# Two-layer transformer kernel: order of the maxima steps, one angle table for layer 1, key rows by a second queue, side jobs between the halves of a step

## What was changed

The maxima steps of a unit are taken in the order that fits the width of the exponential step at the same position; the lead grows from 5 positions to 6. Side jobs are spread so that heavy ones do not share a position, many of them run between the two halves of a position, and the two halves of the feed-forward output are separate jobs. Layer 1 has no angle computation for each of its four blocks: one table of 128 partitions by 512 is computed early, in pieces, and a selecting matmul and two ScalarE copies spread it for each block. The angles of the blocks of layer 0 are cut in three pieces too. For the first two blocks the split of k is shared by VectorE and ScalarE and its rows are loaded by ScalarE's queue, beside SyncE's; the ones are written first and the weights are loaded later. The binarisation of the weights is shared with ScalarE and cut into three jobs. There are two gate buffers instead of one.

```diff
...
-LEAD = 5
+LEAD = 6
 LAG = 2
+TURN = 2
 PRSTEPS = 3
-GATES = 1
+GATES = 2
...
+BY_ACT = {("ks", 0, 0), ("ks", 0, 1)}
 FIXED = {
-    -1: [("stats", 0, 0), ("angle", 0, 0), ("norm", 0, 0, 0), ("sin", 0, 0), ("xt", 0, 0, 0), ("angle", 0, 1),
-         ("cos", 0, 0), ("q", 0, 0), ("k", 0, 0), ("qs", 0, 0), ("ks", 0, 0), ("v", 0, 0), ("kload", 0, 0),
-         ("qload", 0, 0), ("sin", 0, 1), ("cos", 0, 1), ("stats", 0, 1), ("norm", 0, 1, 0), ("angle", 0, 2),
-         ("angle", 0, 3)],
-    0: [("xt", 0, 1, 0)],
-    1: [("q", 0, 1), ("qs", 0, 1), ("qload", 0, 1)],
-    3: [("k", 0, 1), ("ks", 0, 1), ("kload", 0, 1)],
-    4: [("v", 0, 1), ("sin", 0, 2), ("sin", 0, 3)],
...
+    0: [("q", 0, 1), ("angle", 0, 2, 2), ("qs", 0, 1)],
+    1: [("k", 0, 1), ("ks", 0, 1), ("kload", 0, 1, 0, 1, 2), ("wload",), ("angle", 0, 3, 0)],
+    2: [("v", 0, 1), ("angle", 0, 3, 1)],
+    3: [("angle", 0, 3, 2)],
+    4: [("sin", 0, 2), ("sin", 0, 3), ("angle", 1, 0, 0)],
+    5: [("angle", 1, 0, 1)],
+    6: [("angle", 1, 0, 2)],
+    7: [("sin", 1, 0)],
+    8: [("cos", 0, 2), ("norm", 0, 2, 0)],
+    11: [("cos", 0, 3)],
     12: [("xt", 0, 2, 0)],
-    13: [("q", 0, 2), ("qs", 0, 2), ("qload", 0, 2)],
-    15: [("k", 0, 2), ("ks", 0, 2), ("kload", 0, 2)],
-    16: [("v", 0, 2)],
-    17: [("stats", 0, 3), ("norm", 0, 3, 0)],
-    18: [("wprep",)],
-    20: [("xt", 0, 3, 0)],
-    21: [("q", 0, 3), ("qs", 0, 3), ("qload", 0, 3), ("turn", 0), ("turn", 1)],
-    23: [("k", 0, 3), ("ks", 0, 3), ("kload", 0, 3)],
-    24: [("v", 0, 3)],
...
-    26: [("turn", 4), ("turn", 5)],
-    40: [("angle", 1, 0)],
-    43: [("angle", 1, 1)],
-    46: [("angle", 1, 2)],
-    49: [("angle", 1, 3)],
-    53: [("sin", 1, 0)],
-    55: [("cos", 1, 0), ("cos", 1, 1)],
-    57: [("cos", 1, 2), ("cos", 1, 3)],
...
+    18: [("cos", 1, 0)],
+    19: [("turn", 0)],
+    20: [("sign",), ("bin", 0)],
+    22: [("bin", 1)],
+    23: [("deq",)],
+    24: [("norm", 0, 3, 0)],
+    25: [("turn", 1)],
+    27: [("turn", 2)],
+    28: [("xt", 0, 3, 0)],
+    30: [("q", 0, 3), ("qs", 0, 3)],
+    32: [("k", 0, 3), ("ks", 0, 3)],
+    33: [("v", 0, 3)],
+    36: [("turn", 3)],
+    38: [("turn", 4)],
+    40: [("turn", 5)],
 }
-E_REST = {54}
...
+    def put(p, *jobs):
+
+        while p in heavy:
+            p += 1
+        heavy.add(p)
+        if any(job[0] in M_REST for job in jobs):
+            m_rest.add(p)
+        side[p] += jobs
+        return p
...
-        if mi < last:
-            m_at[p] = STEPS[mi]
-            n, t = STEPS[mi]
-            mi += 1
...
+        width = BLK
         if ei < last and p not in rest:
             n, t = STEPS[ei]
             if n in m_end and p >= m_end[n] + LEAD:
                 e_at[p] = STEPS[ei]
-                pv_at[p + LAG] = STEPS[ei]
...
+                width = BLK - exp_step(n, t)[1]
+        if todo_m and p not in m_rest:
+
+            n, left = todo_m[0]
+            t = min(left, key=lambda t: (abs(max_step(n, t)[2] - width), t))
+            left.remove(t)
+            m_at[p] = (n, t)
+            if not left:
+                todo_m.pop(0)
+                m_end[n] = p
+                side[p].append(("msplit", n))
+                side[p + TURN].append(("maxt", n))
+        if p in e_at:
+            n, t = e_at[p]
+            pv_at[p + LAG] = e_at[p]
+            ei += 1
+            if t == UNIT_END[n]:
+                l, b, g = UNITS[n]
+                side[p + LAG].append(("keep", n))
+                side[p + LAG + 1].append(("out", n))
+                if g == NG - 1:
+                    e_end[l, b] = p
+                    q = put(p + LAG + 2, ("at", l, b))
...
+def side_jobs(p, early):
+    return [job for job in SIDE[p] if (job[0] in EARLY and p >= 0) == early]
...
+        TAB = sb("angle_table", [P, 2, BLK], FP32)
+        SEL = sb("row_select", [P, P], FP32)
...
+        def angles(eng, link, job):
+
+            l, b = job[1:3]
+            parts = range(3) if job in TURNED_BY_DVE else job[3:]
+            k, th = angle_rows(l, b)
...
-            for c in (c1, c2, c3):
-                if ("angle", l, b) in BY_DVE:
+
+            def less(c):
+                if job in TURNED_BY_DVE:
                     link(eng.scalar_tensor_tensor(out=th, in0=k, scalar=-c, in1=th, op0=ALU.mult, op1=ALU.add))
                 else:
-                    link(eng.tensor_scalar(TURNS[:, :], k, -c, 0.0, ALU.mult, ALU.add))
-                    link(eng.tensor_tensor(th, th, TURNS[:, :], ALU.add))
-            eng.tensor_scalar(th, th, 3.1415925, -3.1415925, ALU.min, ALU.max).then_inc(angle_ready[l, b], 1)
...
+            if 0 in parts:
...
+            if 1 in parts:
+                less(c1)
+                less(c2)
+            if 2 in parts:
+                less(c3)
+                eng.tensor_scalar(th, th, 3.1415925, -3.1415925, ALU.min, ALU.max).then_inc(angle_ready[l, b], 1)
...
+        def load_rows(eng, kind, dst, which, term_of, done, parts=(0, 1, 2)):
+
+            no = TERM_NO[kind][(kind,) + which]
+            for term in parts:
+                eng.wait_ge(terms[kind], 3 * no + term + 1)
+                for n in range(PARTS):
+                    if term_of[n] == term:
+                        for e in range(2):
+                            at = HALF * e + DH * n
+                            eng.dma_start(dst[at:at + DH, :, :], SPL[kind][HALF * e:HALF * (e + 1), term, :])\
+                              .then_inc(done, 16)
...
+            def load_weights():
+                for n, w in enumerate((w_q, w_k, w_v, w_o1)):
+                    sp.dma_start(WRAW[:, n, :], w).then_inc(ld_w, 16)
+                sp.dma_start(WO0[:, :], w_o0).then_inc(ld_w, 16)
...
+            def spread(job):
+
+                b = job[1]
+                pe.wait_ge(freq_ready, 3)
+                pe.wait_ge(sin_ready[1, 0], 2)
+                pe.wait_ge(cos_ready[1, 0], 1)
+                rows = slice(32 * b, 32 * (b + 1))
+                for n in range(2):
+                    pe.matmul(PS[:, e_bank(E_USE[job] + n), :], SEL[rows, :], TAB[rows, n, :], start=True, stop=True)\
+                      .then_inc(e_full, 1)
 
...
                     if m_now and (turn == 0 or not max_merged(*m_now)):
                         maxima(*m_now, (0, 1) if max_merged(*m_now) else (turn,))
+                    if turn == 0:
+                        for job in side_jobs(p, True):
+                            side_job(job)
                     if pv_now:
                         product(*pv_now, turn)
...
+            def split_with_act(job):
+
+                kind, l, b = job
+                no, i = TERM_NO[kind][job], HALFWAY[job]
+                t, s = T12[kind], SPL[kind]
+                dve.wait_ge(m_read, M_USE[kind[0], l, b] + 1)
+                dve.tensor_tensor(t[:, 0, :], t[:, 0, :], t[:, 1, :], ALU.add).then_inc(halfway, 1)
+                dve.wait_ge(terms[kind], 3 * no + 1)
+                dve.tensor_tensor(t[:, 1, :], t[:, 0, :], s[:, 0, :], ALU.subtract).then_inc(halfway, 1)
+                dve.wait_ge(terms[kind], 3 * no + 2)
+                dve.tensor_tensor(s[:, 2, :], t[:, 1, :], s[:, 1, :], ALU.subtract).then_inc(terms[kind], 1)
...
+            def round_terms(job):
+                kind, l, b = job
+                no, i = TERM_NO[kind][job], HALFWAY[job]
+                t, s = T12[kind], SPL[kind]
+                if no >= 1:
+                    before = previous(TERM_NO[kind], job)
+                    act.wait_ge(k_loaded[before[1:]], 16 * 2 * PARTS)
+                for n in range(2):
+                    act.wait_ge(halfway, 2 * i + n + 1)
+                    act.activation(s[:, n, :], t[:, n, :], ACT.Copy).then_inc(terms[kind], 1)
...
+            def keep_table(job):
+                b = job[1]
+                act.wait_ge(m_read, M_USE["k", 0, b] + 1)
+                for n in range(2):
+                    use = E_USE[job] + n
+                    act.wait_ge(e_full, use + 1)
+                    act.activation(CS[:, b, n, :], PS[:, E_BANK0 + use % E_BANKS, :], ACT.Copy).then_inc(e_read, 1)
...
+                    if p in E_AT and (turn == 0 or not exp_merged(*E_AT[p])):
+                        exps(*E_AT[p], turn)
+                    for job in side_jobs(p, turn == 0):
+                        side_job(job)
 
 
...
-            def binarise():
+            def dequantise():
                 pool.wait_ge(ld_w, 16 * 10)
                 for w in (WGT[:, :], WUT[:, :], WDT[:, :, :].rearrange("p c n -> p (c n)")):
                     link(pool.tensor_scalar(w, w.bitcast(I32), float(np.float32(1.0 / 127.0)), 0.0, ALU.mult, ALU.add))
...
+            def binarise(n):
+
+                pool.wait_ge(alpha_ready, n + 1)
+                pool.wait_ge(signs_ready, n + 1)
+                c, red = ((C0, P), (1, HID0))[n]
+                w = W2T[:, :, :].rearrange("p c n -> p (c n)") if n else W1T[:, :]
+                al, g = AL[:, n, 0:c], HT[:, n, :]
```

(130 more changed lines are left out.)

555 lines of the change are left out of this document (257 added, 298 removed).

## What the kernel has to compute

```python
x = x + _L0_attn_ref(_layernorm(x), w_qkv, w_o, log_scale)    # 16 heads of 8, causal, rotated by inv_freq * exp(log_scale)
x = x + _L0_ffn_ref(_layernorm(x), w1, b1, w2, b2)            # binarised weights, 512 hidden, gelu
x = x + _L1_attn_ref(_layernorm(x), W_q, W_k, W_v, W_o)       # 16 heads of 8, causal, one set of angles for all heads
x = x + _L1_ffn_ref(_layernorm(x), w_gate, w_up, w_down)      # weights / 127, 384 hidden, silu(gate) * up
# attention: softmax over causal(rotate(q) @ rotate(k).T / sqrt(8)) @ v
```

## Where the time went without the edit

| | |
|---|---|
| time, median of 3 | 1165.52 us (1156.34 to 1171.76) |
| the profiled execution | 1163.72 us, span 1161.9 us |
| TensorE (PE) busy | 975.2 us, 84% |
| VectorE (DVE) busy | 744.8 us, 64% |
| ScalarE (ACT) busy | 691.4 us, 60% |
| GpSimd (POOL) busy | 348.1 us, 30% |
| granted TensorE clock, mean | 0.882 |

### Its profile

One profiled execution on the slowest core, in us unless ns is written; L12 is line 12 of the kernel. 1 busy time (PEld: TensorE's weight loads), 2 busy tenths in 40 slices (PEclk: granted clock), 3 DMA queues, 4 the chain that ended last, 5 costly groups with the idle time before them and its releaser, 6 DMA issues. The chain is left out here.

```text
span 1161.9 us, 21715 instructions
## 1 busy us (share of the span) xinstructions
PE 975.2 (84%) x8805; PEld 360.6 (31%) x8805; DVE 744.8 (64%) x893; ACT 691.4 (60%) x1331; POOL 348.1 (30%) x542
## 2 busy tenths in 40 slices
PE   2249558967898899889999988999999899999784
PEld 1113123412234223242223334334332332333342
DVE  9136437646665768957888857885899668762111
ACT  2014215637465578565888845775788658779551
POOL 5845762397352401224001132312111100110411
PEclk9567678867798979899999988998999889999888
DMA  4240221000040400002000100400000000000000
GB/s 107 50 55 17 40 32 25 2 1 1 1 56 2 55 1 2 2 1 29 2 2 2 27 4 2 56 2 10 1 2 2 2 10 2 1 3 2 1 10 10
DMA packets 22027, 18.25 MB, mean 16 GB/s; under 512 B 2664, under 2 KB 21800, under 8 KB 21928
## 3 DMA queue, kind: packets, MB, share of 16 engines
q1 hardware_dynamic: 21112, 16.79, 9.3%
q10 hardware_dynamic: 816, 0.08, 0.1%
HBM read 2.76 MB, written 1.05 MB: 3 GB/s over the span
## 5 line engine op out<-in xcount | busy, mean ns | idle before, releaser
L907 ACT ACTIVATE probs<-ps 128x512 f32<-128x512 f32 (+2 forms) x1152 | 587.1, 573 | 273.9 <-PE ps L570 261.6
L778 DVE TENSOR_REDUCE max_parts<-ps 128x2 f32<-128x1024 f32 (+1 forms) x512 | 582.2, 1183 | 129.0 <-PE ps L551 65.6
L596 PE MATMUL ps<-probs,v_cols 128*32 128x256 f32 (+1 forms) x4864 | 375.4, 387 | 49.6 <-POOL probs L1074 42.9
L547 PE MATMUL ps<-k_rows,q_rows 48*128 48x512 bf16 (+3 forms) x832 | 170.3, 380 | 42.0 <-DMA q_rows<-qs_terms 30.4
L1074 POOL TENSOR_SCALAR_AFFINE_SELECT probs<-probs 128x512 f32<-128x512 f32 x128 | 81.3, 640 | 395.6 <-ACT probs L907 395.3
L570 PE MATMUL ps<-q_rows,k_rows 50*128 50x512 bf16 (+3 forms) x832 | 169.4, 374 | 26.8 <-issue 10.2
L596 PEld LDWEIGHTS ps<-probs,v_cols 128*32 128x32 f32 x4864 | 102.2, 111 | 218.6 <-issue 148.5
L771 DVE TENSOR_REDUCE max_parts<-ps 128x4 f32<-128x512 f32 x64 | 61.1, 955 | 100.2 <-PE ps L551 99.8
L570 PE MATMUL ps<-q_rows,k_rows_early 50*128 50x512 bf16 (+1 forms) x448 | 95.3, 369 | 7.8 <-ACT probs L907 6.0
L570 PEld LDWEIGHTS ps<-q_rows,k_rows 50*128 50x128 bf16 x832 | 44.4, 94 | 178.4 <-ACT probs L907 121.6
L547 PE MATMUL ps<-k_rows_early,q_rows 48*128 48x512 bf16 (+2 forms) x448 | 89.7, 367 | 5.2 <-DVE max_parts L778 2.9
(11 more groups left out here) (150 smaller groups left out, 715.2 us busy)
## 6 DMA issues: line engine op xcount, KB each, us to landing
q_rows<-qs_terms SPq DMA_DIRECT2D x96, 64.0 KB
k_rows<-ks_terms SPq DMA_DIRECT2D x72, 64.0 KB
k_rows_early<-ks_terms SPq DMA_DIRECT2D x24, 64.0 KB
x_res<-in_L_attn_x SPq DMA_DIRECT2D x4, 256.0 KB, 6.0
q_rows<-neg_max_rows SPq DMA_DIRECT2D x64, 4.0 KB
out_x<-x_res SPq DMA_DIRECT2D x4, 256.0 KB, 2.3
w_t<-in_L_ffn_w SPq DMA_DIRECT2D x2, 256.0 KB, 6.6
w_qkv_raw<-in_L_attn_w_qkv SPq DMA_DIRECT2D x1, 192.0 KB, 4.2
```

Source lines behind the costliest of these rows:

```text
L547: last = pe.matmul(PS[:, bank + e, at:at + w], Q[rows, b, 2 * g + pair, P * q:P * (q + 1)], k[rows, 2 * g + pair, 0:w], start=True, stop=( ...
L596: last = pe.matmul(PS[32 * j:32 * (j + 1), O_BANK, q0 + lo:q0 + hi], VX[:, l, kt, v:v + 32], PR[:, s, at + lo:at + hi], start=(kt == 0 and ...
L778: dve.tensor_reduce(MX[:, c, q, 2 * pair:2 * pair + 2], PS[:, 2 * (use % 2):2 * (use % 2) + 2, 0:w], AX.X, ALU.max).then_inc(m_read, 1)
L907: act.activation(PR[:, slot + i, 0:w_all], PS[:, E_BANK0 + use % E_BANKS, 0:w_all], ACT.Exp, scale=SCALE)\
```

## Timing with the edit

Faster: a run takes 7.5% less time than it did.

| | before | after |
|---|---|---|
| median | 1164.02 us | 1076.22 us (1073.14 to 1081.32, 4 runs) |
| ratio of the times | | 0.925, 95% interval 0.918 to 0.932 |
| span of the profiled execution | 1161.9 us | 1074.1 us |
| granted TensorE clock, mean | 0.882 | 0.92 |

The kernel became 88 us faster. Busy times first, from the page of the kernel after. VectorE and ScalarE do the same work as before (744.8 and 691.4 us there), GpSimd 62 us less. TensorE has the same matmuls but is busy for 938.9 instead of 975.2 us, at the higher clock; its idle time fell from 186.7 to 135.2 us. So about 36 of the 88 us are shorter busy time and 52 us are waits that went.

What follows compares the result with a forecast made beforehand. Bounds: TensorE's waits for first rows and GpSimd's late masks, GpSimd's angle tables with a low clock in 240:300, VectorE in wide stretches. Gains less 4 us given back sum to 83 us: 1165.5 - 83 = 1082.5; range 1040 to 1128.

Steps and rivals of the forecast that it cites:

- the terms for the start: At the start: 12 us off TensorE's 30.4 us wait for first query rows, and 13 us back in 60:90.
- 12 us off the first wait for rows by a second queue: Start: key rows by a second queue, ones first and weights later, take 12 us off TensorE's 30.4 us wait.
- 13 us from the stretch 60:90: 60:90, TensorE working 13.23 of 30 us: GpSimd angles ahead of the first maxima split, cut and moved, give back 13 us.
- 28 us of mask waits and 12 us of clock for GpSimd: One angle table and weights in pieces save 28 of 42.9 us mask waits; TensorE's 0.67 clock in 240:300 rises, 12 us.
- 15 us for the matched widths: Wide stretches: matching wins only VectorE's idle time, 2.15 us in 60, about 15 us over the span with shorter units.
- a term of 4 us: The lead of 6, the eight spreading copies and the rounding on ScalarE give back 4 us of the gain.
- 7 us for halved side jobs and gate buffers: Halved side jobs and two gate buffers together: 7 us gained.
- The way to a slower kernel that the prediction named: Short narrow steps: TensorE awaits masks some 2 us in each of 32 units, clock falls; slower by over 2%: 0.04.
- the step from there to 1195: Mask waits, the clock falling as in 240:300 and spread-out side jobs delaying layer 1 would end near 1195 us.

## Review

### Why the prediction was right, though its terms were not

The forecast was 1082 us (1040 to 1128); measured were 1076.22 us, from 1164.02. That the sum of 83 us came so near to 88 is luck in good part: the terms for the start were over-priced by some 20 us, and the order of the maxima and the lead were under-priced by more.

**The main cause.** The largest part of the 88 us is the order of the maxima steps by width together with the longer lead and the later turn of the maxima (TensorE's transposing of what GpSimd has split). With both undone the kernel took 1127.82 us, 52 us more. With lead and turn undone alone it took 1092.36, with the order undone alone 1106.57. The two act in different ways. Undoing lead and turn gave TensorE 15 us more idle time, and its waits for GpSimd's split of the maxima rose from 3.2 to 21.1 us. Undoing the order gave it 26 us more busy time for the same matmuls and 4 us more idle time; in one stretch of 110 us its clock was 0.92 instead of 1.00.

The second part is GpSimd: with its weight and angle arithmetic left out of the kernel before, that took 1130.06 us, 37 us less than the kernel before beside it (ratio 0.968). The kernel after without order, lead and turn has a ratio of 0.969. The totals meet, but the ways to them do not: that kernel is 13 us ahead at the end of layer 0, block 0 (147.4 against 160.1 us) and 5 us behind at the last unit. The parts were priced in different kernels, and they do not simply add, as the table shows.

| | natural order | widths matched |
|---|---|---|
| before, GpSimd work left out, lead 5 | 1130.06 | 1123.96 |
| after, lead 5 | 1127.82 | 1092.36 |

The match is worth 35 us in the kernel after and nothing that can be measured in the kernel before with GpSimd relieved (ratios 0.966 and 0.968). Putting the side jobs behind both halves of a position again cost 11 to 14 us with the widths matched. Whether that, or the spacing of the heavy jobs, is what makes the match pay was not shown, as neither was undone in the natural order. Of the 37 us gained between 105 and 180 us, leaving out the weights gives 18, and undoing the order, the lead and the turn takes back 2; what makes the other 17 or so (the spacing of jobs, the work moved behind this point, the split of k shared with ScalarE) stays open. The two gate buffers and the single angle table were not tried alone.

**Point by point.** The prediction took 12 us off the first wait for rows by a second queue. It got 2: the first maxima matmul began at 50.65 us before and at 48.60 us after. The timelines say why; first the kernel before, then after (start, time of issue, queue):

```profile
23.59 8.04 SPq L481 DMA_DIRECT2D k_rows<-ks_terms  x12
...
36.46 10.63 SPq L481 DMA_DIRECT2D q_rows<-qs_terms  x12
```

```profile
23.74 7.93 SPq L519 DMA_DIRECT2D q_rows<-qs_terms  x12
27.79 8.97 ACTq L519 DMA_DIRECT2D k_rows<-ks_terms  x12
```

The second copies were issued 8.7 us sooner, and landed 2 us sooner. The last of them was issued by 36.8 us, and TensorE waited on until 48.6. In 20:50 the transfers moved 53 GB/s with two queues, in 20:51 before 58 GB/s with one. So what set the landing here was the transfers, not their issue. The Trainium skill says the same in "DMA: Bandwidth & Descriptors", section "Issuing engines are not separate DMA queues": copies started by different engines run on the same 16 DMA engines, and more issuers save only the issue time. By that, the two queues could win no more than the issue, and the trace agrees.

It took 13 us from the stretch 60:90, for angles that GpSimd had ahead of the first split of the maxima. The first unit's output came only 3.4 us sooner, and 2 of these are the first wait. The reading was wrong. In the kernel before GpSimd's angles end at 56.7 us. What then stands ahead of the first split at 68.8 us are the splits of q and k of the second block:

```profile
56.07 0.61 POOL L419 TENSOR_SCALAR cos_sin<-cos_sin 128x512 f32<-128x512 f32 x1
...
68.79 0.20 POOL L1061 CAST neg_max_bf<-neg_max 128x16 bf16<-128x16 f32 x1
```

The first split comes at 69.4 us in the kernel after, no sooner. The long stand of TensorE in that stretch, 10.2 us up to 85.65, lies behind copies. The maxima rows were issued at 75.24 us, behind twelve copies of key rows in the same queue, and in 78:84 no engine worked while the transfers went on:

```profile
75.24 1.35 SPq L505 DMA_DIRECT2D q_rows<-neg_max_rows  x2
```

```profile
78.00:84.00 6.00, 0.00 (x0) 0.00 (x0) 0.00 (x0) 0.00 (x0) 0.00 (x0) 0.50 0.56 63
```

In the kernel after the same copies are issued at 74.80 us, and TensorE stands 6.5 us up to 82.36. The start as a whole was over-priced by some 20 us.

It took 28 us of mask waits and 12 us of clock for GpSimd. That term came near: 40 forecast, 37 measured with the work left out of the kernel before. In the kernel after the waits for masks are down from 42.9 to 2.0 us, and the clock in 240:300 is 0.89 instead of 0.67. Its reason was half right. With 32 us of such work put back into the new order the kernel took 1081.68 us, 5 to 9 us more and not clear of the spread. So it is not the amount of GpSimd work alone: it costs where masks stand behind it.

It took 15 us for the matched widths, from a bound: VectorE idled 2.15 of 60 us in 840:900. This step failed in size. That window is one of the fullest of the kernel; in 772:876, which overlaps it, VectorE idled 19 of 104 us. Nor do the 15 us come out of the row, whose share would be 42 us over the whole span. In the kernel after, undoing the match cost 27 to 30 us, with 25 us more of VectorE's waits. Alone on the kernel before it brought 12.5 us, close to the forecast, but not for the forecast's reason: VectorE's waits before maxima steps behind the first 110 us did not fall (176 and 184 us).

It booked the longer lead as a cost, in a term of 4 us with the copies that spread the angle table. This step had the wrong sign. With the lead of 5 and the early turn back the kernel took 16 us more, in the natural order 21 us more. The wait behind it stood in the trace of the kernel before, 20.9 us of TensorE for GpSimd's split of the maxima, and the sum had no term for it; it is 3.2 us in the kernel after. It took 7 us for halved side jobs and gate buffers; the halves alone gave 11 to 14.

The way to a slower kernel that the prediction named, that short steps would leave TensorE waiting for masks in every unit, did not come: TensorE waits 2.0 us for masks in the kernel after, and 14.6 us when the side jobs go behind the halves. Its price was not worked out in full either: 32 units at 2 us are 64 us on 1082, and the step from there to 1195 had no terms.

### What to carry to other kernels

A bound on the gain of a reordering must be read over the whole stretch where it acts, short units and shared positions included; the fullest window gives the smallest answer. On an engine off the critical path, look for what stands behind a long job in its queue rather than for its total: 19 us of weights before two masks cost 18 to 20 us to the end of the kernel, 32 us put back into the new order 5 to 9. Look for engines that meet too early: 20.9 us of waits for a short split of the maxima went when the step that needs it came one position later and the lead grew by one. Parts of a schedule can be worth little alone and much together, so a change of several parts is priced by undoing each in the new kernel as well as by adding it to the old one.

### What was not expected of the hardware

GpSimd took much longer for a TENSOR_SCALAR with one operation than for one with two. In the kernel before (mean ns in the second column), line 408 multiplies and adds, line 409 only subtracts, and line 406 only multiplies by a per-partition operand, on the same 128 by 512 float32; line 395 subtracts and multiplies by two per-partition operands:

```profile
L409 POOL TENSOR_SCALAR cos_sin<-cos_sin 128x512 f32<-128x512 f32 x6 | 9.0, 1495 | 0.5
...
L406 POOL TENSOR_SCALAR cos_sin<-cos_sin,freq 128x512 f32<-128x512 f32 x4 | 6.3, 1569 | 0.4
...
L408 POOL TENSOR_SCALAR cos_sin<-cos_sin 128x512 f32<-128x512 f32 x6 | 3.7, 621 | 0.5
...
L395 POOL TENSOR_SCALAR x_norm<-x_res,ln_mv,ln_tmp 128x128 f32<-128x128 f32 x60 | 47.2, 799 | 3.3 <-POOL ln_tmp L1053 3.0 <-PE ps L570 0.2
```

In the kernel after, the subtraction is written as times 1 plus a constant, the multiplication with a second one by 1 behind it (line 475), and the norm as multiply and add:

```profile
L446 POOL TENSOR_SCALAR x_norm<-x_res,ln_tmp 128x128 f32<-128x128 f32 x64 | 29.1, 469 | 1.8
...
L475 POOL TENSOR_SCALAR angle_table<-angle_table,freq 128x512 f32<-128x512 f32 x1 | 0.7, 686 | 0.1
...
L478 POOL TENSOR_SCALAR angle_table<-angle_table 128x512 f32<-128x512 f32 x1 | 0.6, 618 | 0.1
```

1495 became 618 ns, 1569 became 686 ns and 799 became 469 ns. The third pair has two operations on both sides, so the number of operations is not all of it. In its table of which engine to use for elementwise work, the Trainium skill says of GpSimd that "1-input is roughly line-rate" ("GPSIMD Engine Reference", section 4.1, "Engine selection"); the rows show a factor of 2.4 between two forms of such an operation. What of the form makes it was not tried.
